# A graph and expert network in one launch: source records read back in pieces inside the first sums, and DVE's loop there written out

## The diff under test

The wait for the whole read-back leaves `prepare`. `aggregate` gets an argument `pieces`, given in layer 0 alone: SyncE issues the read-back as four transfers, of chunks 0 to 15, 16 to 47, 48 to 95 and 96 to 143, each with a semaphore of its own. POOL waits for a piece and casts its indices where the first chunk of the piece is gathered, DVE waits where its first one-hot is made. Without `pieces` there is one cast of all chunks, as before. In all three layers DVE's loop over 8 x 16 chunks becomes 144 chunks written out, with constants for indices.

```diff
@@ prepare, SyncE
-                sp.dma_start(c.rec_s[:], c.by_src.rearrange("(p c) f -> p c f", p=P)[:, :, 0:RS]).then_inc(reloaded, 16)
-                sp.wait_ge(reloaded, 16)
@@ aggregate
+        edges_of = pieces[1] if pieces else (0, CH)
+        starts = {first: k for k, first in enumerate(edges_of[:-1])}
+        refilled = [s.sem(f"refilled{k}") for k in range(len(starts))]
...
+            if pieces:
+                @block.sync
+                def _(sp):
+                    for k, first in enumerate(edges_of[:-1]):
+                        sp.dma_start(rec[:, first:edges_of[k + 1], :], pieces[0][:, first:edges_of[k + 1], :])\
+                            .then_inc(refilled[k], 16)
+                    for sem in refilled:
+                        sp.wait_ge(sem, 16)
+
             @block.gpsimd
             def _(pool):
-                pool.tensor_copy(at[:], rec[:, :, index]).then_inc(placed, 1)
-                pool.wait_ge(placed, 1)
                 for q in range(CH):
+                    if q in starts:
+                        if pieces:
+                            pool.wait_ge(refilled[starts[q]], 16)
+                        end = edges_of[starts[q] + 1]
+                        pool.tensor_copy(at[:, q:end], rec[:, q:end, index]).then_inc(placed, 1)
+                        pool.wait_ge(placed, starts[q] + 1)
                     pool.wait_ge(summed, q + 1)
...
-                def one_hot(chunk, j):
+                def one_hot(chunk):
+                    j = chunk % DEEP
                     dve.wait_ge(summed, chunk + 1)
-                    low = rec[:, bass.ds(chunk, 1), lo:lo + 1].rearrange("p a b -> p (a b)")
+                    if pieces and chunk in starts:
+                        dve.wait_ge(refilled[starts[chunk]], 16)
+                    low = rec[:, chunk, lo:lo + 1]
...
-                def add(chunk, j, tiles):
-                    tile = tiles[j % KNOWN]
+                def add(chunk, tiles):
                     dve.wait_ge(summed, DEEP + chunk + 1)
                     dve.wait_ge(added, LEAD + chunk)
-                    there = flat[:, bass.ds(tile * D, D)]
-                    dve.tensor_tensor(there, there, part[j % LEAD][:], ALU.add).then_inc(added, 1)
+                    there = flat[:, bass.ds(tiles[chunk % KNOWN] * D, D)]
+                    dve.tensor_tensor(there, there, part[chunk % LEAD][:], ALU.add).then_inc(added, 1)
...
-                with dve.Fori(0, LOOPS - 1) as i:
-                    for j in range(DEEP):
-                        if j % KNOWN == 0:
-                            tiles = tiles_of(nc, c, dve, order, i * DEEP + j)
-                        one_hot(i * DEEP + j + LEAD, (j + LEAD) % DEEP)
-                        add(i * DEEP + j, j, tiles)
...
+                for chunk in range(CH):
+                    if chunk % KNOWN == 0:
+                        tiles = tiles_of(nc, c, dve, order, chunk)
                     if chunk + LEAD < CH:
-                        one_hot(chunk + LEAD, (j + LEAD) % DEEP)
-                    if j % KNOWN == 0:
-                        tiles = tiles_of(nc, c, dve, order, chunk)
-                    add(chunk, j, tiles)
+                        one_hot(chunk + LEAD)
+                    add(chunk, tiles)
@@ layer0_messages
-    aggregate(nc, c, "l0a", 0, c.rec_s, S_OTHER, S_LO, S_W, c.rows[0:N, :], c.X)
+    aggregate(nc, c, "l0a", 0, c.rec_s, S_OTHER, S_LO, S_W, c.rows[0:N, :], c.X,
+              pieces=(c.by_src.rearrange("(p c) f -> p c f", p=P)[:, :, 0:RS], (0, DEEP, 3 * DEEP, 6 * DEEP, CH)))
```

More of the change, by code:

```diff
@@ L275, in prepare @@
         landed = [s.sem(f"landed{b}") for b in range(RINGS)]
-        pads_landed, reloaded = s.sem("pads_landed"), s.sem("reloaded")
+        pads_landed = s.sem("pads_landed")
         stored = [s.sem(f"stored{k}") for k in range(2)]
@@ L822, in tiles_of, with aggregate @@
     return tiles
-def aggregate(nc, c, tag, order, rec, index, lo, weight, table, total, clear=False, ahead=None, dense=None):
+def aggregate(nc, c, tag, order, rec, index, lo, weight, table, total, clear=False, ahead=None, dense=None, pieces=None):
     with Stage(nc, tag) as s:
@@ L880, in one_hot @@
                     else:
-                        w = rec[:, bass.ds(chunk, 1), weight:weight + 1].rearrange("p a b -> p (a b)")
-                        dve.tensor_scalar(hot[j][:], c.iota[:, 0:P], low, w,
+                        dve.tensor_scalar(hot[j][:], c.iota[:, 0:P], low, rec[:, chunk, weight:weight + 1],
                                           ALU.is_equal, ALU.mult).then_inc(marked, 1)
-                def add(chunk, j, tiles):
-                    tile = tiles[j % KNOWN]
+                def add(chunk, tiles):
                     dve.wait_ge(summed, DEEP + chunk + 1)
                     dve.wait_ge(added, LEAD + chunk)
-                    there = flat[:, bass.ds(tile * D, D)]
-                    dve.tensor_tensor(there, there, part[j % LEAD][:], ALU.add).then_inc(added, 1)
+                    there = flat[:, bass.ds(tiles[chunk % KNOWN] * D, D)]
+                    dve.tensor_tensor(there, there, part[chunk % LEAD][:], ALU.add).then_inc(added, 1)
                 for j in range(LEAD):
-                    one_hot(j, j)
-                with dve.Fori(0, LOOPS - 1) as i:
-                    for j in range(DEEP):
-                        if j % KNOWN == 0:
-                            tiles = tiles_of(nc, c, dve, order, i * DEEP + j)
-                        one_hot(i * DEEP + j + LEAD, (j + LEAD) % DEEP)
-                        add(i * DEEP + j, j, tiles)
-                for j in range(DEEP):
-                    chunk = (LOOPS - 1) * DEEP + j
+                    one_hot(j)
+                for chunk in range(CH):
+                    if chunk % KNOWN == 0:
+                        tiles = tiles_of(nc, c, dve, order, chunk)
                     if chunk + LEAD < CH:
-                        one_hot(chunk + LEAD, (j + LEAD) % DEEP)
-                    if j % KNOWN == 0:
-                        tiles = tiles_of(nc, c, dve, order, chunk)
-                    add(chunk, j, tiles)
+                        one_hot(chunk + LEAD)
+                    add(chunk, tiles)
             @block.tensor
```

## The computation

```python
# layer 0: messages of the source rows, summed at the other end
h = jnp.einsum('nf,ef->ne', x, weight)
out = jax.ops.segment_sum(vals[:, None] * h[col], row, num_segments=N_NODES)
# layer 1: the same over four relations, with a node's table per relation
total_msg = total_msg + (xs @ W_rel[r] + b_rel[r]) * w_r[:, None]
agg = jax.ops.segment_sum(total_msg, dst, num_segments=n)
# layer 3: plain sum of neighbours
neigh = jax.ops.segment_sum(feature[src], dst, num_segments=n)
```

## Where the time went without the edit

| | |
|---|---|
| time, median of 3 runs | 2669.69 us (2669.68 to 2669.74) |
| the profiled execution's own time | 2665.76 us |
| its span | 2664.0 us |
| granted TensorE clock, mean | 0.918 |
| PE busy | 2085.1 us (78%) |
| DVE busy | 1739.4 us (65%) |
| POOL busy | 1561.3 us (59%) |
| ACT busy | 656.2 us (25%) |

### Its profile

One profiled execution on the slowest core, in us unless ns is written; L12 is line 12 of the kernel. 1 busy time (PEld: TensorE's weight loads), 2 busy tenths in 40 slices (PEclk: granted clock), 3 DMA queues, 4 the chain that ended last, 5 costly groups with the idle time before them and its releaser, 6 DMA issues. The chain is left out here.

```text
span 2664.0 us, 23922 instructions
## 1 busy us (share of the span) xinstructions
PE 2085.1 (78%) x5190; PEld 893.5 (34%) x5190; DVE 1739.4 (65%) x4493; ACT 656.2 (25%) x1801; POOL 1561.3 (59%) x1563
## 2 busy tenths in 40 slices
PE   6986887678878788777989849485788777588975
PEld 3442223234334344333433224243222224133232
DVE  7765774388888878762156850625999992456853
ACT  3530001122222222220000011004777774010000
POOL 5775776477777777765667720003888870047720
PEclk9998999889989998998999979778999998799987
DMA  5556664099999999994267710004666640057711
GB/s 192 210 209 165 209 211 128 25 403 407 405 406 399 406 392 410 399 385 140 80 199 210 203 44 0 8 17 160 222 219 219 205 161 17 0 176 209 209 40 51
DMA packets 184319, 542.87 MB, mean 204 GB/s; under 512 B 47132, under 2 KB 49648, under 8 KB 179392
## 3 DMA queue, kind: packets, MB, share of 16 engines
q0 software_dynamic: 136080, 459.45, 48.2%
q1 hardware_dynamic: 48128, 82.20, 9.5%
HBM read 485.86 MB, written 55.69 MB: 203 GB/s over the span
## 5 line engine op out<-in xcount | busy, mean ns | idle before, releaser
L1559 POOL DMA_INDIRECT m_rows<-in_L_ffn_w_rows,m_memory x512 | 508.4, 993 | 183.2 <-issue 111.3
L1531 PE MATMUL m_out<-m_rows,m_diag 128*128 128x512 f32 x1024 | 495.9, 637 | 131.1 <-ACT m_diag L1497 131.0
L1653 DVE SCALAR_TENSOR_TENSOR m_rows<-XL,m_rows 128x512 f32<-128x512 f32 x512 | 335.1, 689 | 91.9 <-DMA m_rows<-in_L_ffn_w_rows,m_memory 90.3
L1531 PEld LDWEIGHTS m_out<-m_rows,m_diag 128*128 128x128 f32 x1024 | 199.8, 202 | 387.4 <-issue 223.5
L1497 ACT ACTIVATE m_diag<-ident,m_value 128x128 f32<-128x128 f32 x512 | 163.6, 390 | 500.7 <-DVE m_value L1659 500.7
L1852 PE MATMUL t_part<-t_mess,t_hot 128*128 128x512 f32 x288 | 159.5, 635 | 85.6 <-DVE t_mess L1897 68.5
L925 PE MATMUL l0a_part<-l0a_rows,l0a_hot 128*128 128x512 f32 x288 | 155.3, 636 | 47.8 <-DMA l0a_rows<-rows,l0a_at 42.0
L1791 POOL DMA_INDIRECT t_rows<-rows,t_at x144 | 164.8, 1145 | 29.9 <-issue 20.7
L1878 DVE TENSOR_TENSOR tg_total<-tg_total,t_part 128x1024 f32 x144 | 174.2, 1210 | 10.1 <-issue 7.0
L642 POOL DMA_INDIRECT by_dst<-loose_d,slot x136 | 133.0, 978 | 76.8 <-issue 40.2
L339 POOL DMA_INDIRECT by_src<-pre_ring,slot x136 | 134.6, 990 | 59.1 <-issue 39.9
(11 more groups left out here) (394 smaller groups left out, 3062.9 us busy)
## 6 DMA issues: line engine op xcount, KB each, us to landing
t_fil<-by_src SPq DMA_DIRECT2D x36, 1040.0 KB, 5.7
m_rows<-in_L_ffn_w_rows,m_memory POOLq DMA_INDIRECT x512, 6.1
rows<-l1t_row SPq DMA_DIRECT2D x32, 256.0 KB, 2.0
l1w_w<-in_L_gnn_W_rel SPq DMA_DIRECT2D x4, 1024.0 KB
l1h_w<-in_L_gnn_W_ffn SPq DMA_DIRECT2D x2, 2048.0 KB, 7.4
l0a_rows<-rows,l0a_at POOLq DMA_INDIRECT x144, 3.6
l1a_rows<-rows,l1a_at POOLq DMA_INDIRECT x144, 3.7
t_rows<-rows,t_at POOLq DMA_INDIRECT x144, 3.9
```

Of the source, the lines that this page charges most:

```text
L1531: pe.matmul(out[u][:], diag[slot][:], rows[slot][:, D:2 * D], start=h == 0 and k == 0, stop=h == HEADS - 1 and k == TOPK - 1).then_inc(use ...
L1559: pool.indirect_dma_start(rows[slot][:], None, a["L0_ffn_w_rows"], bass.IndirectOffsetOnAxis(ap=memory[T % 2][:, h * TOPK + k:h * TOPK + k ...
L1653: last = dve.scalar_tensor_tensor(out=rows[first + k][:, 0:D], in0=c.XL[:, T, :], scalar=1.0, in1=rows[first + k][:, 0:D], op0=ALU.mult, o ...
```

## Timing with the edit

Run time stayed within half a per cent, down by 0.38%.

| | before | after |
|---|---|---|
| time, median of 6 runs | 2669.68 us (2665.23 to 2673.03) | 2658.47 us (2656.69 to 2663.95) |
| the profiled execution's own time | 2665.76 us | 2657.58 us |
| its span | 2664.0 us | 2655.9 us |
| granted TensorE clock, mean | 0.918 | 0.918 |
| PE, DVE, POOL, ACT busy, us | 2085.1, 1739.4, 1561.3, 656.2 | 2088.7, 1744.0, 1561.7, 656.1 |

The ratio of the two times, after over before, is 0.9962, 95% interval 0.9952 to 0.9973: 10.1 us less (7.2 to 12.8, as 2669.68 times one minus the ratio). The medians alone differ by 11.2 us. Executions of one kernel differ by up to 8 us in this table, so two traces alone don't size this gain.

A forecast was written before the change was run, and what follows sets the result against it. The first layer's sums were taken as bound by gather issue on POOL, with a bare wait ahead. A gain of 9.5 less 1.8 us took 7.7 us off 2669.7, giving 2662.0 us, between 2658.3 and 2666.0.

The forecast's parts named there:

- The wait ahead of the sums is bare: Before layer 0's first gather: nothing else works during the read-back, so needing 16 of 144 chunks gains 9.5 us.
- Three more casts on POOL: In layer 0's sums: the added casts with their waits, at most 0.43 + 0.42 us each, rather 0.6, give 1.8 us back.
- The later pieces meet the first gathers: Start of layer 0's sums: 9.6 us of transfer delays gathers' landing, but buffers leave 20 us and PE catches up.
- DVE's loop is off the path: Sums of layers 0, 1 and 3: POOL's gather issue binds, so writing the loop out is worth about nothing.
- The way to a slower kernel: Three stages of sums: fetching written-out code makes DVE the limit, 22 us more, 2684 us; chance of slower 0.05.

## Afterwards

### Why the prediction was right, and which term was mis-sized

The kernel was forecast at 2662.0 us, between 2658.3 and 2666.0, and took 2658.47: inside, but at the edge. The forecast gain of 7.7 us stands against a measured one of 10.1 us (7.2 to 12.8) by the ratio and 11.2 us by the medians. The main cause is the one named: the first gather of layer 0 goes out some 10 us earlier (at 232.44 instead of 242.90 us of the trace, 0.7 us of which is chance), as it waits for 16 chunks' records (3.1 us from issue to cast) and no longer for 144 chunks' (13.8 us, with the end of the stage in it). Moving the transfer without cutting it left the time within its interval of unchanged (ratio 0.9993, 0.9984 to 1.0002), and cutting it with DVE's loop kept gave 8.8 us.

- **The wait ahead of the sums is bare, and worth 9.5 us.** Right. The first piece was put at 3.2 us by taking the 2.0 us of a plain transfer as fixed and a ninth of the rest; it took 3.1. The first gather was expected at 233.3 us and came at 232.44 in this trace, where the read-back was issued at 228.54 because the preparation had ended 0.7 us sooner (last store row copied at 224.77 instead of 225.48 us); the change doesn't act there, and the two other kernels with four pieces (one with DVE's loop kept, one that reads the late pieces twice) copied that row at 225.58 and 225.39 and sent their first gather at 233.36 and 232.77. Counted from that copy, the term is 9.6 to 10.0 us in the three of them.
- **Three more casts on POOL cost 1.8 us.** This is the term that was mis-sized. They cost 0.4 us by the whole stage (179.56 us from first to last gather against 179.15) and 0.7 by three steps of 1.48 us against 1.25. The mistake was to price each at 0.6 us, by its own length and wait: that was a guess below the 0.43 and 0.42 us of the whole record's cast and wait, read ahead of an idle POOL. A cast of 32 or 48 chunks takes 0.24 to 0.27 us, starts the moment the gather before it ends, and its wait of 0.27 us takes the place of the 0.30 us gap that a gather has ahead of it anyway. With 0.4 to 0.7 in place of 1.8, and the wait at 9.6 to 10.0 us, the sum is 8.9 to 9.6 us. The traces agree: counted from the same copy, the last gather of layer 0 goes out 9.2 to 9.6 us earlier in the three kernels with pieces.
- **The later pieces meet the first gathers, and that costs nothing.** Right, and tested. In the first 20 us the gathers landed after 4.9 us in the median, 1.2 us later than the first ones before. A kernel that read the last three pieces twice had them land after 6.3 us, sent its 144 gathers in the same 179.6 us and was as fast within the noise (ratio 0.9957, 0.9944 to 0.9970). A gather's buffer is wanted again only 16 chunks, 20 us, later, so POOL, which sets the pace, kept its 0.30 us gaps.
- **DVE's loop is off the path, written out or not.** Right as far as it can be measured. Written out alone it gave a ratio of 0.9995 (0.9986 to 1.0003), and the stages of layers 1 and 3 took 182.6 and 182.7 us from first to last gather, against 182.7 and 182.9 with the loop. The Trainium skill, page "Runtime: NRT & Kernel Launch", section "Instruction fetch mechanics", says that a taken branch out of the fetched window stalls, and that kernels therefore prefer to be written out; no run here shows a gain from writing out. DVE has some 0.2 us of slack in each 1.25 us, which would hide a short stall.
- **The way to a slower kernel,** DVE held up by its own longer code, did not come about: the kernel with the loop written out alone was not slower.

What stays open is the last microsecond or two. The kernel with pieces and loop gained 8.8 us, the one with pieces and written-out code 10.1, and the written-out code alone 1.3 us with zero in its interval. The traces place 9.2 to 9.6 us by the end of layer 0's sums, and that lies inside the intervals of all the kernels with pieces; what goes beyond it is within the noise, and no stage of the sums would carry it. With 9.2 to 9.6 us off, an estimate of the changed kernel's time is 2660.1 to 2660.5 us; that the measured 2658.47 lies at the very edge of the forecast range is chance as much as the mis-sized term.

### What to carry to other kernels

Where a stage starts with a whole table read back and works through it in order, the stage needs only the first piece to begin: cut the read (here at 16 chunks, as many as there are buffers; other cuts were not tried) and let the rest land beside the work. Moving the read past the barrier without cutting it brought nothing here. Look for the engine that sets the pace, price added instructions by what they add between two of its steps rather than by their own duration, and leave the code of engines that wait for it alone.

### What the runs showed of the hardware that was not expected

- Reading back 32 bytes out of each record is slow for its bytes. 18432 packets (128 partitions x 144 chunks) for 0.59 MB took 12.8 us in each of the three kernels that read them at once. Less the 2.0 us of a plain transfer that is 10.8 us, or 55 GB/s, against the 203 GB/s that the whole kernel averages. As an estimate, with the packets spread evenly, it is 9.4 ns for each of the 1152 packets on one of 16 engines; that packets and not bytes set the time is not shown, as no run changed the size of a packet. The Trainium skill, page "DMA: Bandwidth & Descriptors", section "Bandwidth", gives about 10.5 ns a packet for a small load issued from GpSimd. The estimate here, for a load issued from SyncE, is near that figure if both count the packets of one engine.
- SyncE took 8.30 us of the trace for the issue of four such transfers, up to 4.1 us for one, where a single one took 0.62 us. Nothing waited for it here, as POOL cast the second piece without a pause, but the later pieces leave and land late: the third and fourth landed after 10.9 us in the median.
- The first gather of layers 1 and 3 occupies POOL for 4.58 and 4.60 to 4.61 us, in all six kernels, where that of layer 0 takes 1.0 to 1.1 and most others 0.95. The cause was not looked for.
